# Attention scores as fp32r products of 64 rows, two heads at a time in the two halves of the array

## The diff under test

Queries and keys are split into two fp32r parts in place of three bf16 parts. The four combinations of them are 64 rows, and the transposes put two heads of different key groups into the 128 rows: a score product reads one half, and two of them stand in the two halves of the array. The copies that repeat the parts go from ScalarE to GpSimd. A unit now holds two heads of each of two key groups, so that the columns of the projections and the rows of the output weights are in another order. The first projections' weights land in the space of the exponentials and are put in order by ScalarE. The gates of the second residual are bounded in the last batch and no longer in the first. The diff, cut:

```diff
-    TERMS = 6
-    QW = TERMS * D
+    PARTS = 4
+    HALF = P // 2
+    PAIRS = H // 2
+    GP = G // 2
...
+        heads_only = ctx.enter_context(ExitStack())
+        parted = heads_only.enter_context(nc.sbuf_tensor("parted", [P, TT, HG, PARTS, D], F32))
+        heads_only.close()
...
-        q6 = att("q6", [P, 2, H, TERMS, D], BF16)
-        k6 = att("k6", [P, TT, G, TERMS, D], BF16)
 
         vn = att("vn", [P, 2, TT, G, D])
         v_aug = att("v_aug", [P, 2, TT, G, YROWS])
-        qT = att("qT", [QW, 2, H, N], BF16)
-        kT = att("kT", [QW, 2, G, N], BF16)
+        qT = att("qT", [P, 2, PAIRS, N], F32R)
+        kT = att("kT", [P, 2, GP, N], F32R)
         probs = att("probs", [P, 4, R, N])
+        flat = probs[:, :, :, :].rearrange("p b r n -> p b (r n)")
+        w_raw = flat[:, 0, 0:KC * QKV].rearrange("p (k n) -> p k n", k=KC)
+        mod_small = flat[:, 3, 0:4 * C]
...
+            w_rows = woT.rearrange("(j k r d) n -> j r d k n", j=2, k=KC, d=D)
+            for r in range(R):
+                for j in range(2):
+                    at = (2 * r + j) * D
+                    sp.dma_start(w_o[at:at + D, :, :], w_rows[j, r]).then_inc(wrest_in, 16)
...
+            def double_parts(n, tt):
+
+                m = n * TT + tt
+                q, k = parted[:, tt, 0:H, :, :], parted[:, tt, H:HG, :, :]
+                pool.wait_ge(lo_done, m + 1 + 1)
+                pool.tensor_copy(q[:, :, 1:3, :], q[:, :, 0:4:3, :]).then_inc(parts_done, 1)
+                pool.tensor_copy(k[:, :, 1, :], k[:, :, 3, :]).then_inc(parts_done, 1)
+                pool.tensor_copy(k[:, :, 2, :], k[:, :, 0, :]).then_inc(parts_done, 1)
+
+            for tt in range(TT):
+                double_parts(0, tt)
...
+            def root(b):
+                pool.wait_ge(ln_eps, b + 1)
+                pool.tensor_tensor(rstd[:, :], var_eps[:, :], minus_half[:, 0:TT], ALU.pow).then_inc(ln_rstd, 1)
+
+            for b in range(B - 1):
+                double_parts(b + 1, 0)
+                double_parts(b + 1, 1)
+                if b:
+                    root(b - 1)
+                double_parts(b + 1, 2)
+                double_parts(b + 1, 3)
...
-            def repeat_parts(n, tt):
-
-                act.wait_ge(hi_done, n * TT + tt + 1)
-                act.wait_ge(mid_done, 2 * (n * TT + tt) + 2)
-                q, k = q6[:, tt % 2, :, :, :], k6[:, tt, :, :, :]
-                act.copy(q[:, :, 2:5:2, :], q[:, :, 0:1, :].broadcast_to([P, H, 2, D])).then_inc(parts_done, 1)
-                act.copy(q[:, :, 3, :], q[:, :, 1, :]).then_inc(parts_done, 1)
-                act.copy(k[:, :, 3:6:2, :], k[:, :, 0:1, :].broadcast_to([P, G, 2, D])).then_inc(parts_done, 1)
-                act.copy(k[:, :, 2, :], k[:, :, 1, :]).then_inc(parts_done, 1)
+            def order_weights():
+
+                act.wait_ge(wattn_in, 48)
+                for a, heads in ((0, H), (C, G), (C + KV, G)):
+                    for j in range(2):
+                        mine = w_qkv[:, :, a:a + heads * D].rearrange("p k (b j d) -> p k b j d", j=2, d=D)[:, :, :, j, :]
+                        of = a + j * heads // 2 * D
+                        act.copy(mine, w_raw[:, :, of:of + heads // 2 * D].rearrange("p k (b d) -> p k b d", d=D)
+                                 ).then_inc(w_ordered, 1)
 
             def take_q(n, parity, tt):
 
-                act.wait_ge(q_turned, 2 * (n * TT + tt) + 2 + 4)
-                act.copy(qT[:, parity, 8:16, tt * P:(tt + 1) * P],
-                         psM_b[0:QW, 1, :].rearrange("p (h t) -> p h t", h=8)).then_inc(tr_done, 1)
+                act.wait_ge(q_turned, 2 * (n * TT + tt) + 2 + 2 * TT)
+                act.copy(qT[:, parity, R:2 * R, tt * P:(tt + 1) * P],
+                         psM[:, 1, :].rearrange("p (h t) -> p h t", h=R)).then_inc(tr_done, 1)
...
+            order_weights()
             scale_x(0)
             take_qkv(0, range(TT))
             for j in range(2):
                 act.wait_ge(modr_ps, j + 1)
                 act.copy(mod_small[0:B, 2 * C * j:2 * C * (j + 1)], psY[0:B, j, 0:2 * C]).then_inc(row_copied, 1)
-            for tiles in ((0, 1), (2, 3)):
-                for tt in tiles:
-                    repeat_parts(0, tt)
-                for tt in tiles:
-                    take_q(0, 0, tt)
+            for tt in range(TT):
+                take_q(0, 0, tt)
+            act.wait_ge(mod_out, 16)
...
-                q, k = q6[:, tt % 2, :, :, :], k6[:, tt, :, :, :]
+                hi, lo = parted[:, tt, :, 0, :], parted[:, tt, :, 3, :]
                 dve.wait_ge(q_turned, 2 * m + 2)
                 dve.wait_ge(k_turned, 2 * n + tt // 2 + 1)
-                dve.tensor_tensor(qk, qk, rn[:, 0:HG, :].broadcast_to([P, HG, D]), ALU.mult).then_inc(rest_done, 1)
+                dve.tensor_tensor(qk, qk, rn[:, 0:HG, :].broadcast_to([P, HG, D]), ALU.mult).then_inc(normed, 1)
                 dve.tensor_tensor(vn[:, parity, tt, :, :], v, rn[:, HG:, :].broadcast_to([P, G, D]),
                                   ALU.mult).then_inc(v_done, 1)
                 dve.tensor_copy(v_aug[:, parity, tt, :, 0:D], v).then_inc(v_done, 1)
-                dve.wait_ge(rest_done, 3 * m + 1)
-                dve.tensor_copy(q[:, :, 0, :], qk[:, 0:H, :]).then_inc(hi_done, 1)
-                dve.tensor_copy(k[:, :, 0, :], qk[:, H:, :]).then_inc(hi_done, 1)
-                dve.wait_ge(hi_done, 2 * m + 2)
-                dve.tensor_tensor(qk[:, 0:H, :], qk[:, 0:H, :], q[:, :, 0, :], ALU.subtract).then_inc(rest_done, 1)
-                dve.tensor_tensor(qk[:, H:, :], qk[:, H:, :], k[:, :, 0, :], ALU.subtract).then_inc(rest_done, 1)
-                dve.wait_ge(rest_done, 3 * m + 3)
-                dve.tensor_copy(q[:, :, 1, :], qk[:, 0:H, :]).then_inc(mid_done, 1)
-                dve.tensor_copy(k[:, :, 1, :], qk[:, H:, :]).then_inc(mid_done, 1)
-                dve.wait_ge(mid_done, 2 * m + 2)
-                dve.tensor_tensor(q[:, :, 5, :], qk[:, 0:H, :], q[:, :, 1, :], ALU.subtract).then_inc(lo_done, 1)
-                dve.tensor_tensor(k[:, :, 4, :], qk[:, H:, :], k[:, :, 1, :], ALU.subtract).then_inc(lo_done, 1)
+                dve.wait_ge(normed, m + 1)
+                dve.tensor_copy(hi.bitcast(F32R), qk).then_inc(hi_done, 1)
+                dve.wait_ge(hi_done, m + 1)
+                dve.tensor_tensor(lo.bitcast(F32R), qk, hi, ALU.subtract).then_inc(lo_done, 1)
 
             def take_q(n, parity, tt):
 
-                dve.wait_ge(q_turned, 2 * (n * TT + tt) + 1 + 4)
-                dve.tensor_copy(qT[:, parity, 0:8, tt * P:(tt + 1) * P],
-                                psM_b[0:QW, 0, :].rearrange("p (h t) -> p h t", h=8)).then_inc(trq_done, 1)
+                dve.wait_ge(q_turned, 2 * (n * TT + tt) + 1 + 2 * TT)
+                dve.tensor_copy(qT[:, parity, 0:R, tt * P:(tt + 1) * P],
+                                psM[:, 0, :].rearrange("p (h t) -> p h t", h=R)).then_inc(trq_done, 1)
...
-                vb = vn[:, parity, :, g:g + 1, :].broadcast_to([P, TT, R, D])
-                dve.tensor_tensor(prod[:, :, :, :], yn[:, :, :, :], vb, ALU.mult).then_inc(prod_done, 1)
+                first = 2 * (g // 2)
+                vb = vn[:, parity, :, first:first + 2, :].rearrange("p t (o j) d -> p t o (j d)", o=1)
+                pairs = lambda a: a.rearrange("p t (q j) d -> p t q (j d)", j=2)
+                dve.tensor_tensor(pairs(prod[:, :, :, :]), pairs(yn[:, :, :, :]), vb.broadcast_to([P, TT, 2, 2 * D]),
+                                  ALU.mult).then_inc(prod_done, 1)
                 dve.wait_ge(prod_done, m + 1)
                 dve.tensor_reduce(dots[:, :, :], prod[:, :, :, :], AX.X, ALU.add).then_inc(dots_done, 1)
                 dve.wait_ge(dots_done, m + 1)
-                dve.tensor_tensor(prod[:, :, :, :], vb,
-                                  dots[:, :, :].rearrange("p t (r o) -> p t r o", o=1).broadcast_to([P, TT, R, D]),
-                                  ALU.mult).then_inc(along_done, 1)
-                dve.wait_ge(along_done, m + 1)
+                for q in range(2):
+                    dve.tensor_tensor(prod[:, :, 2 * q:2 * q + 2, :], vn[:, parity, :, first:first + 2, :],
+                                      dots[:, :, 2 * q:2 * q + 2].rearrange("p t (j o) -> p t j o", o=1).broadcast_to(
+                                          [P, TT, 2, D]), ALU.mult).then_inc(along_done, 1)
+                dve.wait_ge(along_done, 2 * m + 2)
...
+            dve.wait_ge(modr_ps, 2)
...
+                if not begin:
+
+                    dve.wait_ge(lo_done, B * TT + 1)
+                    dve.wait_ge(v_done, 2 * B * TT + 1)
+                    dve.wait_ge(xT_ps, B * KC)
+                    modulate_gates(1, qkv[:, :, 0:C], xhat[:, :, :])
...
-                    dve.wait_ge(modr_done, 1)
-                    modulate_gates(1, xhat[:, :, :], h_nat[:, :, :])
...
-                pe.wait_ge(parts_done, 4 * (m + 1))
```

(91 more changed lines are left out.)

## The computation

```python
mod = (_silu(L0_c) @ L0_wmod).reshape(L0_c.shape[0], 6, 1, -1)
sa, ca, ga, sb, cb, gb = (mod[:, n] for n in range(6))   # ga, gb: sign * max(|g|, 0.25)
h = _layernorm(x) * (1 + ca) + sa
q, k = _rms_norm(q), _rms_norm(k)            # heads of h @ Wq.T, h @ Wk.T; v of h @ Wv.T
attn = softmax(einsum('bhqd,bhkd->bhqk', q, k) * scale)
y = einsum('bhqk,bhkd->bhqd', attn, v)
y = y - sum(y * vn, -1) * vn                 # vn = v / |v|
x = x + ga * (y @ Wo.T)
h = _layernorm(x) * (1 + cb) + sb
x = x + gb * ffn(h)                          # router, top-p choice of experts, silu(gate) * up, down
```

## Baseline

| | us |
|---|---|
| median of 3 runs | 602.86 (600.1 to 602.94) |
| the profiled execution, its own time | 604.48 |
| its span in the trace | 602.7 |
| first score product, start | 50.3 |
| first and last exponential of the attention, start | 51.0, 278.5 |
| TensorE products, busy in the span | 487.2 (81%) |
| VectorE, busy | 369.0 (61%) |
| ScalarE, busy | 285.6 (47%) |
| GpSimd, busy | 172.2 (29%) |
| mean granted clock of TensorE, share of full speed | 0.892 |

### Profiler output for the unedited kernel

The page is one execution under the profiler, slowest core; times in us unless marked ns, Lnnn a source line. Parts: engine busy times, 40 slices in busy tenths (PEclk is TensorE's granted clock), DMA queues, the critical chain, the costliest instruction groups (busy, mean ns, idle before and its releaser), DMA issues. The chain is left out here.

```text
span 602.7 us, 10627 instructions
## 1 busy us (share of the span) xinstructions
PE 487.2 (81%) x3498; PEld 354.8 (59%) x3499; DVE 369.0 (61%) x903; ACT 285.6 (47%) x409; POOL 172.2 (29%) x182
## 2 busy tenths in 40 slices
PE   3747978598799879987533389999999799999980
PEld 3243323234344434423433289999999799999980
DVE  2695585849944994485859445747475375666440
ACT  2255678466777678775000043545253354353320
POOL 1006000200000000000000125656666466676642
PEclk9956979789899999989655579999999899999996
DMA  8340000120020002002023126474766365645432
GB/s 286 109 138 1 2 1 1 45 95 2 1 71 1 2 0 71 2 2 70 1 70 109 36 72 175 86 189 103 174 133 144 58 155 120 180 100 101 75 58 29
DMA packets 33239, 46.20 MB, mean 77 GB/s; under 512 B 5556, under 2 KB 24756, under 8 KB 33208
## 3 DMA queue, kind: packets, MB, share of 16 engines
q0 software_dynamic: 11936, 22.50, 18.4%
q1 hardware_dynamic: 21272, 23.30, 12.1%
HBM read 32.86 MB, written 12.93 MB: 76 GB/s over the span
## 5 line engine op out<-in xcount | busy, mean ns | idle before, releaser
L507 ACT ACTIVATE probs<-psS 128x1024 f32<-128x1024 f32 x128 | 124.1, 1023 | 18.4 <-PE psS L1149 18.1
L1328 PE MATMUL psS<-hs_hi,w_hi 128*128 128x256 f32 x400 | 115.4, 289 | 6.9 <-issue 3.6
L1328 PE MATMUL psS<-hs_lo,w_hi 128*128 128x256 f32 x400 | 114.3, 286 | 0.0
L1328 PE MATMUL psS<-hs_hi,w_lo 128*128 128x256 f32 x400 | 114.2, 285 | 0.0
L399 POOL DMA_INDIRECT out<-y_sel,idx_out x50 | 86.2, 1724 | 45.0 <-DVE y_sel L1033 34.9
L1328 PEld LDWEIGHTS psS<-hs_hi,w_hi 128*128 128x128 f32 x400 | 77.5, 194 | 8.6 <-issue 8.5
L1149 PE MATMUL psS<-qT,kT 96*128 96x512 bf16 x256 | 73.3, 402 | 10.6 <-ACT probs L507 8.9
L1328 PEld LDWEIGHTS psS<-hs_hi,w_lo 128*128 128x128 f32 x400 | 77.5, 194 | 0.0
L1328 PEld LDWEIGHTS psS<-hs_lo,w_hi 128*128 128x128 f32 x400 | 77.5, 194 | 0.0
L1258 PE MATMUL psY<-probs,v_aug 128*32 128x512 f32 x512 | 71.7, 633 | 0.0
L386 POOL DMA_INDIRECT h_sel<-h_rows,idx_in x50 | 52.4, 1049 | 41.8 <-PE psM L1314 17.4
(11 more groups left out here) (180 smaller groups left out, 814.5 us busy)
## 6 DMA issues: line engine op xcount, KB each, us to landing
w_in<-gateT SPq DMA_DIRECT2D x8, 512.0 KB
w_in<-upT SPq DMA_DIRECT2D x8, 512.0 KB
w_in<-downT SPq DMA_DIRECT2D x8, 512.0 KB
x_all<-x SPq DMA_DIRECT2D x4, 512.0 KB, 7.9
mod_rows<-mod_table SPq DMA_DIRECT2D x4, 512.0 KB, 6.8
h_rows<-mod_rows POOLq DMA_DIRECT2D x4, 512.0 KB
h_rows<-h_nat SPq DMA_DIRECT2D x4, 512.0 KB, 3.1
out<-x_all SPq DMA_DIRECT2D x4, 512.0 KB, 3.9
```

The source lines that it names most:

```text
L507: act.activation(probs[:, gk % 4, 2 * pair:2 * pair + 2, :], psS[:, pair, :, :], ACT.Exp, scale=ATT_SCALE).then_inc(probs_done, 1)
L1328: mm = pe.matmul(ps[:, i * SW:(i + 1) * SW], w, v[:, k, :], start=at == 0, stop=at == 3 * KC - 1)
```

## Expected

TensorE was taken to bind most of a batch of about 60 us, ScalarE in places. Savings of 22 + 5 + 4 us less 4 us added gave 27 us, hence 576 us, range 558 to 594.

## On the chip

Run time went down by 4.4%.

The kernel after takes 575.12 us (median of 4 runs, 573.67 to 577.54) against 602.9 us before: a ratio of 0.9555, with a 95% interval of 0.9522 to 0.9589, or 27.8 us less. The trace after is that of the longest of its four executions (577.54 us, mean granted clock 0.897 against 0.904 to 0.905 in the others), so that its stages together are some 2 us longer than in the median one.

| us | before | after | less |
|---|---|---|---|
| ahead of the first exponential | 51.0 | 48.5 | 2.5 |
| first to last exponential ("the loop") | 227.5 | 205.7 | 21.8 |
| to the first product of the experts | 68.4 | 68.6 | -0.2 |
| experts, to the end | 255.8 | 252.9 | 2.9 |

A forecast was written before the change was run, and what follows sets the result against it.

The forecast's parts named there:

- shorter score products: Attention loop, TensorE: two halves at a time take a unit's four score products from 1.03 us to 0.5 us plus 0.2 us tail.
- fewer stalls in the attention loop: Attention loop: less copying on ScalarE and less splitting on VectorE show partly as fewer stalls, 5 us.
- the time ahead of the first score: Ahead of the first score, where four tiles are split one after another: 4 us less.
- the doubling copies on GpSimd and the moved gates: TensorE waiting for GpSimd's doubling of parts, and second gates ahead of the last batch's sums: 4 us added for both.
- five operations fewer: Splitting queries and keys on VectorE: five casts and subtractions a tile drop out.
- 64 units, 22 us: Attention loop: 0.35 us saved on score products in each of 64 units becomes 22 us of time.
- the wait for GpSimd that the prediction feared: Slower case: TensorE waits for GpSimd, halves do not overlap, clock falls; some 10 us net, 613 us; chance of slower 0.06.

## Afterwards

### Why the time came out right and the sum behind it wrong

The forecast was 576 us, and 575.12 us was measured. The sum behind it booked 22 us to shorter score products, 5 us to fewer stalls in the attention loop (from the first to the last exponential), 4 us to the time ahead of the first score, and 4 us of cost for the doubling copies on GpSimd and the moved gates. That the total of 27 us held (27.8 us) is luck: its terms were off in both directions.

**The main cause is VectorE's shorter split of queries and keys.** In place of eight operations and 1.93 us a tile it takes two and 0.76 us, 18.7 us less over 16 tiles. (The prediction counted five operations fewer; it is six.) With three operations of 1.40 us a tile in all put in ahead of it, the kernel after took 595.17 us, 20.0 us more: 0.9 us for each us on VectorE. By that rate the 18.7 us are worth about 17 of the 27.8 us. This is an estimate from these two numbers, since the kernel before was not run with a shorter split; the prediction had the split, together with the relief of ScalarE, at no more than its 5 + 4 us. VectorE is busy only 61% of the span, but it works in order, and TensorE's transposes and projections wait for banks and parts that VectorE frees behind the split: with the longer split TensorE's transposes of queries and its output projections waited 12.7 us in the loop for VectorE's normalised outputs, which stand behind the split, in place of 7.4 us.

**The step that failed is the largest term, the 22 us for the scores.** The pace was read well: the two halves run side by side, and the four products of a unit came down from 0.96 to 0.67 us a unit, 0.29 where 0.35 was counted. What failed is "64 units, 22 us", that TensorE's saving becomes time in each unit. With the products made longer by 0.42 us a unit (128 rows, no halves), the kernel took 582.12 us, only 7.0 us more, for 27 us of product time. With the short products kept and the gates, the split's length and the copies put back, it took 603.41 us against 602.4 us before. So this term is worth between nothing and some 5 us: 0.29/0.42 of 7.0 us is 4.8 us, while the second run shows none. Neither run keeps all else equal. In the first the granted clock over the loop rose to 0.97 from 0.93, which can have given product time back; from the two batches at an equal clock, which took 1.5 and 2.3 us more for 6.7 us of product time each, the same working gives 5.2 us for four batches (an estimate). In the second the split was 0.23 us a tile longer than before the change, which at 0.9 is worth 3.3 us over 16 tiles; with 603.41 against 602.4 us that would leave the scores some 2 us.

Where that saving goes is seen in the last batch, which has no split and no transposes of queries. It has 16 units with 0.29 us less each, 4.6 us in all, and shrank by 0.6 us (44.3 to 43.7 us); with the gates taken out of it, it took 43.8 us, and with everything but the score products put back 42.9 us. A little of the difference may be the clock: the granted clock in this batch was 0.96 before and in the run with all but the scores put back, and 0.92 after the change. Exponentials that follow one another start 0.92 us apart (four take 3.77 us, one 1.03), so ScalarE needs 1.84 us a unit. Before, TensorE's unit of 0.96 + 1.00 us was 0.12 us above that, and no more than this could be gained in a unit with nothing else in it; after, TensorE has 0.67 + 1.00 us and waits for ScalarE. The timelines of ScalarE and of TensorE in the last batch, after:

```profile
218.69 3.77 ACT L531 ACTIVATE probs<-psS 128x1024 f32<-128x1024 f32 x4 [0.78 <-PE psS L1177]
```

```profile
234.41 0.49 PE L1177 MATMUL psS<-qT,kT 64*128 64x512 f32 x2
235.28 0.51 PE L1177 MATMUL psS<-qT,kT 64*128 64x512 f32 x2 [0.38 <-ACT probs L531]
235.72 1.07 PE L1286 MATMUL psY<-probs,v_aug 128*32 128x512 f32 x8
```

The second pair sits idle until ScalarE has emptied its bank. The Trainium skill, page "TensorEngine Tiling (Array Packing)", section Performance Considerations, says that tiling speeds up TensorE but not the emptying of PSUM, and that after a fourfold speedup the copy out of PSUM may become the bottleneck; this trace agrees already with two halves, with 1.84 us of exponentials, which read PSUM, against 1.67 us of products.

**The moved gates were booked as a cost and are a gain.** Put back into the first batch they cost 5.4 us (580.51 us), of which the traces place 3.9 us in the loop and ahead of it: there they stand ahead of the next batch's normalisation, for which TensorE's transposes wait (the longest such wait is 6.5 us before, 2.8 us after and 6.7 us with the gates put back). In the last batch VectorE has room for them: without them it took 43.8 us, with them 43.7 us.

**The copies on GpSimd** were booked as a cost too; with the same copies on ScalarE the kernel after took 579.83 us, 4.7 us more. How much of that the copies are is open: in the traces only 0.6 us lie before the end of the loop, and 2.7 us in the experts, which this edit does not touch. It is not the relief of ScalarE as such: in the kernel before, the same move alone made it slower, 610.61 us, a ratio of 1.0128 (1.0066 to 1.0189). TensorE's own waits for GpSimd's copies after the change are 2.2 us in the loop, so the wait for GpSimd that the prediction feared stayed small.

**Ahead of the first exponential** 2.5 us were gained and not 4. Three operations more on VectorE for each of the four tiles moved this by 4.7 us for 5.6 us of work, so here, too, VectorE's split is what counts. By that rate its 4.7 us less for four tiles are worth 3.9 us (an estimate); what took back the rest is not shown.

The single parts add up to 22 to 32 us (17 for the split, 4 to 5.4 for the gates, 0.6 to 4.7 for the copies, 0 to 5 for the scores) against 27.8 us measured. With the split, the gates, the copies and the longer ScalarE copy of turned queries put back together, nothing was left of the gain that can be measured, so these carry it between them. Whether the scores' share is nothing or a few us stays open, since it depends on what surrounds them.

### What to carry to other kernels

A saving on the busiest engine is worth something only in those stretches where that engine is what the others wait for. Before booking it for every unit of a loop, ask in a unit with nothing else in it what the next engine takes: here ScalarE's 1.84 us stood directly behind TensorE's 1.96 us. An engine that is busy 61% of the time may carry most of a gain (here about 17 of 27.8 us, an estimate) if its work stands, in program order, ahead of what frees a buffer for others; lengthening that work by a known amount shows what it is worth.

### What the hardware showed that was not expected

In the kernel before, with the two score products of a pair put into separate rows, one of 64 rows and one of 32, the bf16 products did not run side by side: four took 1.27 us where four of 96 rows took 0.96 us, while fp32r products of 64 rows each, in the two halves, took 0.67 us. The Trainium skill, page "TensorEngine Tiling (Array Packing)", section Key Properties, says that a change of the tiling mode drains TensorE; the two row counts in turn would be such changes at every product. The 1.27 us are in line with it, but no run here separates that cause.

In that run, which took 643.85 us, the granted clock also fell, although TensorE was busy for more of the attention loop: busy 249.8 of 270.2 us at a mean granted clock of 0.82, against 199.2 of 227.5 us at 0.93 before. (These are means of stretches at the full clock, 2.4 GHz, and at half of it, 1.2 GHz; part of the greater busy time is the lower clock itself, since there the four products took 2.14 us in place of 1.27.) The windows of the two loops, that run first (window, length, engines' busy times, clock, share of the transfers, GB/s), then before:

```profile
51.50:321.70 270.20, 249.75 (x1251) 92.41 (x1253) 153.11 (x438) 168.87 (x220) 11.57 (x10) 0.82 0.06 20
```

```profile
51.00:278.50 227.50, 199.19 (x1254) 82.93 (x1252) 152.71 (x438) 165.55 (x220) 11.45 (x10) 0.93 0.07 24
```

In the kernel after, with score products of all 128 rows, the clock over the loop was 0.97, with busy 197.4 of 209.3 us. So a busy TensorE in the profile did not by itself keep the clock up; why it fell in the first case stays open.
